# Context of two of eight key chunks as three float16 products, in a fused token-MLP, attention and expert-FFN kernel

**Trace summary.** The page is one execution under the profiler, slowest core; times in us unless marked ns, Lnnn a source line. Parts: engine busy times, 40 slices in busy tenths (PEclk is TensorE's granted clock), DMA queues, the critical chain, the costliest instruction groups (busy, mean ns, idle before and its releaser), DMA issues.

```text
span 342.1 us, 7276 instructions
## 1 busy us (share of the span) xinstructions
PE 332.7 (97%) x2122; PEld 139.0 (41%) x2122; DVE 264.3 (77%) x454; ACT 254.2 (74%) x495; POOL 153.7 (45%) x159
## 2 busy tenths in 40 slices
PE   6989999999999999999999999999999999999995
PEld 2424333333443434443434444434443434343553
DVE  7899958647676888787988798878888896846563
ACT  1268796668787979788787878787878787777772
POOL 4201321173645465647373737383647465613210
PEclk9999999999999999999999999999999999999998
DMA  5400230044343535454545453544454545544303
GB/s 178 146 27 3 45 81 0 2 92 136 89 117 95 122 89 145 103 131 115 131 92 154 92 153 90 145 101 130 90 152 94 152 92 144 124 131 137 86 0 92
DMA packets 76682, 35.02 MB, mean 102 GB/s; under 512 B 65686, under 2 KB 74456, under 8 KB 76536
## 3 DMA queue, kind: packets, MB, share of 16 engines
q1 hardware_dynamic: 74916, 32.13, 37.9%
q0 software_dynamic: 192, 2.25, 1.8%
q10 hardware_dynamic: 1556, 0.43, 0.5%
HBM read 2.74 MB, written 4.46 MB: 21 GB/s over the span
## 4 chain that ended last, share of the span: by engine, by line
PE 88%; DVE 8%; ACT 1%; issue 1%; DMA 0%; SPq 0%; DVEq 0%; ACTq 0%
PE ps_o L649 34%; PE ps_s L599 26%; PE ps_a L677 3%; PE ps_c L712 3%; PE ps_c L657 3%; PE ps_a L695 2%; PE ps_b L698 2%; PE ps_a L698 2%; PE ps_b L695 2%; PE ps_a L696 2%; PE ps_b L696 2%; PE ps_o L634 1%; PE ps_a L634 1%; DVE table L1104 1%; PE ps_s L787 1%
## 5 line engine op out<-in xcount | busy, mean ns | idle before, releaser
L907 ACT ACTIVATE probs<-ps_s 128x1024 f32<-128x1024 f32 x128 | 130.6, 1036 | 10.7 <-PE ps_s L599 8.3
L649 PE MATMUL ps_o<-probs,xn 128*64 128x512 f32 x512 | 118.0, 599 | 0.0
L599 PE MATMUL ps_s<-lo_hi,hi_lo 64*128 64x512 f16 x256 | 76.7, 378 | 0.0
L599 PE MATMUL ps_s<-hi_lo,lo_hi 64*128 64x512 f16 x256 | 75.8, 378 | 0.0
L505 POOL TENSOR_TENSOR lnstat<-lnstat,minus_half 128x8 f32<-128x8 f32 x31 | 60.9, 1964 | 2.4
L649 PEld LDWEIGHTS ps_o<-probs,xn 128*64 128x64 f32 x512 | 33.5, 136 | 66.7 <-issue 60.7
L1214 DVE SCALAR_TENSOR_TENSOR h_lo<-h_hi,h 128x512 f16<-128x512 f16 x56 | 46.1, 822 | 5.8
L511 POOL TENSOR_TENSOR hl<-xn,hl 128x512 f16<-128x512 f32 x16 | 18.6, 1160 | 68.2 <-DVE hl L1190 68.2
L599 PE MATMUL ps_s<-hi_lo 64*128 64x512 f16 x128 | 48.1, 376 | 0.0
L599 PE MATMUL ps_s<-lo_hi 64*128 64x512 f16 x128 | 48.1, 376 | 0.0
L1209 DVE TENSOR_SCALAR h_hi<-h 128x512 f16<-128x512 f32 x56 | 31.1, 555 | 16.4 <-ACT h L930 16.4
(11 more groups left out here) (207 smaller groups left out, 592.9 us busy)
## 6 DMA issues: line engine op xcount, KB each, us to landing
wsel<-table SPq DMA_DIRECT2D x56, 193.0 KB, 2.2
lo_hi<-hi_lo SPq DMA_DIRECT2D x32, 128.0 KB, 2.3
out_h<-y_out SPq DMA_DIRECT2D x15, 256.0 KB, 2.6
stage<-in_experts POOLq DMA_DIRECT2D x1, 2064.0 KB, 8.0
wide<-stage SPq DMA_DIRECT2D x8, 129.0 KB, 2.1
hi_lo<-hl SPq DMA_TRANSPOSE x16, 3.1
out_h<-y_out SPq DMA_DIRECT2D x4, 64.0 KB, 1.9
yn_t<-hl SPq DMA_TRANSPOSE x15, 3.1
```

The lines of the kernel that those rows point to most:

```text
L599: m = pe.matmul(ps_s[:, c % 2, f * HALF:(f + 1) * HALF], keys[f][:, c * P:(c + 1) * P], queries[f][:, f * HALF:(f + 1) * HALF], start=(n = ...
L649: m = pe.matmul(ps_o[f * D:(f + 1) * D, :], xn[:, q, c * D:(c + 1) * D], probs[:, c, f * HALF:(f + 1) * HALF], start=(c == 0), stop=(c == ...
L907: act.activation(probs[:, c, :], ps_s[:, c % 2, :], ACT.Exp, scale=float(D) ** -0.5, accum_out=denom[:, q, c:c + 1]).then_inc(s_exp, 1)
```

**Old kernel.**

| | before |
|---|---|
| device time, median of 3 | 344.13 us (344.11 to 344.51) |
| the profiled execution | 344.23 us, span 342.1 us, granted TensorE clock 0.997 |
| TensorE matmul busy | 332.7 us (97%) |
| VectorE busy | 264.3 us (77%) |
| ScalarE busy | 254.2 us (74%) |
| GpSimd busy | 153.7 us (45%) |
| chain that ended last | PE 88%, DVE 8%, ACT 1% |

**Computes.**

```python
def _L0_attn_ref(inputs):
    d_k = jnp.asarray(inputs.shape[-1], dtype=inputs.dtype)
    scores = jnp.einsum('bnd,bmd->bnm', inputs, inputs) / jnp.sqrt(d_k)
    weights = jax.nn.softmax(scores, axis=-1)
    context = jnp.einsum('bnm,bmd->bnd', weights, inputs)
    return context
...
h = _L0_tok_ref(x, ...)
h = h + _L0_attn_ref(_layernorm(h, axis=-1))
h = h + _L0_ffn_ref(_layernorm(h, axis=-1), ...)
```

**Change tried.** From batch 3 on, the context of key chunks 0 and 4 is formed as three float16 products (high x by high probs, low x by high probs, high x by low probs) in place of one float32 product. ScalarE copies the chunk's exponentials to float16, GpSimd subtracts that from the float32 exponentials to get the low part, and TensorE waits for GpSimd. The parts `hl` of the normed rows are read by the context as well, so they get two slots. The order of work on GpSimd and ScalarE gets the new steps at two places of a turn each.

```diff
+SPLIT_CHUNKS = (0, 4,)
+FIRST_SPLIT = 3
...
+        probs_part = [at("probs_part0", [P, 2, T], F16, 28 * T),
+                      at("probs_part1", [P, 2, T], F16, 24 * T)]
...
-        hl = sb("hl", [P, NT, 2 * D], F16)
+        hl = sb("hl", [P, 2, NT, 2 * D], F16)
...
+        def split(i, c):
+
+            return c in SPLIT_CHUNKS and not (isinstance(i, int) and i < FIRST_SPLIT)
+
+        def parts_before(i, c):
+            return len(SPLIT_CHUNKS) * (i - FIRST_SPLIT) + SPLIT_CHUNKS.index(c)
...
+            def probs_low(i, c):
+
+                wait(pool, s_p_hi, parts_before(i, c) + 1)
+                part = probs_part[SPLIT_CHUNKS.index(c)]
+                pool.tensor_tensor(part[:, 1, :], probs[:, c, :], part[:, 0, :], ALU.subtract).then_inc(s_p_lo, 1)
+
             def turn(i, q, has):
+                if split(i, 0):
+                    probs_low(i, 0)
                 if has(1) and not (isinstance(i, int) and i == 0):
                     low_x(i + 1, 1 - q)
                 if has(-4):
                     add_low(i - 4)
                 if has(-1):
                     rstd(1, n2, i - 1)
+                if split(i, 4):
+                    probs_low(i, 4)
+                if has(-1):
                     low_y(i - 1)
                 if has(2):
                     rstd(0, n1, i + 2)
...
+                    if split(i, c):
+                        context_split(i, q, c)
+                        continue
                     wait(pe, s_exp, 8 * i + c + 1)
                     for f in range(2):
                         m = pe.matmul(ps_o[f * D:(f + 1) * D, :], xn[:, q, c * D:(c + 1) * D],
                                       probs[:, c, f * HALF:(f + 1) * HALF], start=(c == 0), stop=(c == NT - 1))
                     m.then_inc(s_pv, 1)
+
+            def context_split(i, q, c):
+
+
+                wait(pe, s_p_lo, parts_before(i, c) + 1)
+                part = probs_part[SPLIT_CHUNKS.index(c)]
+                for n, (x_part, p_part) in enumerate(((0, 0), (1, 0), (0, 1))):
+                    for f in range(2):
+                        m = pe.matmul(ps_o[f * D:(f + 1) * D, :], hl[:, q, c, x_part * D:(x_part + 1) * D],
+                                      part[:, p_part, f * HALF:(f + 1) * HALF],
+                                      start=(c == 0 and n == 0), stop=(c == NT - 1 and n == 2))
+                m.then_inc(s_pv, 1)
...
+            def probs_high(i, c):
+
+                wait(act, s_exp, 8 * i + c + 1)
+                act.activation(probs_part[SPLIT_CHUNKS.index(c)][:, 0, :], probs[:, c, :], ACT.Identity).then_inc(s_p_hi, 1)
+
...
                 if has(0) and not begun:
                     exps(i, q, 0)
+                if split(i, 0):
+                    probs_high(i, 0)
                 if has(2) and not begun:
                     square(n1, xsq, i + 2)
...
                 if has(0):
                     exps(i, q, 2)
+                if split(i, 4):
+                    probs_high(i, 4)
                 if has(-3):
                     add_bo(i - 3, ps_c[:, :])
...
             def norm_x(b, q):
                 norm(0, n1, b, xn[:, q, :])
-                if not isinstance(b, int) or b >= 1:
-                    dve.wait_ge(s_hilo[1 - q], (b - 1 - (1 - q)) * 8 + 16)
-                dve.tensor_copy(hl[:, :, 0:D], tiles(xn[:, q, :])).then_inc(n1["hi"], 1)
+                wait(dve, s_hilo[q], (b - q) * 8)
+                wait(dve, s_pv, 8 * (b - 2) + SPLIT_CHUNKS[-1] + 1)
+                dve.tensor_copy(hl[:, q, :, 0:D], tiles(xn[:, q, :])).then_inc(n1["hi"], 1)
```

More of the change, by code:

```diff
@@ L236, in tower @@
         s_pv = sem("s_pv")
+        s_p_hi = sem("s_p_hi")
+        s_p_lo = sem("s_p_lo")
         s_ctx = sem("s_ctx")
@@ L378, in turned @@
                 sp.dma_start_transpose(hi_lo[:, q, :].rearrange("p (k t) -> p k t", t=P),
-                                       hl[:, :, :].rearrange("p k d -> p (k d)")).then_inc(s_hilo[q], 16)
+                                       hl[:, q, :, :].rearrange("p k d -> p (k d)")).then_inc(s_hilo[q], 16)
             def swap(b, q):
@@ L513, in low_x @@
             def low_x(b, q):
-                low(n1, xn[:, q, :], hl[:, :, 0:D], hl[:, :, D:2 * D], b)
+                low(n1, xn[:, q, :], hl[:, q, :, 0:D], hl[:, q, :, D:2 * D], b)
             def low_y(b):
```

**Predicted.** The prediction took TensorE to bound the kernel where the change acts. From the time before it took 5.1 us saved on TensorE and gave back 1 us for VectorE's loss, reaching 340.0 us, range 338.4 to 343.8.

**After the run.** Slower: a run takes 3.8% more time than it did.

| | before | after |
|---|---|---|
| device time, median | 344.12 us (343.94 to 344.51, 4 runs) | 357.35 us (357.13 to 357.94, 4 runs) |
| ratio of the times | | 1.0385 (95% interval 1.0367 to 1.0403) |
| a steady turn | 17.67 us | 18.75 us |

The change makes the kernel 13.2 us slower. The turns are the mean distance between GpSimd's low parts of yn from about 103 us on, over 11 turns before, (297.60 - 103.18) / 11, and over 10 after, (293.18 - 105.69) / 10. The granted clock is 1.00 in the steady stretch of both.

What follows compares the result with a forecast made beforehand.

Steps and rivals of the forecast that it cites:

- the hold: On VectorE while GpSimd subtracts: its float16 rest takes 1.53 us where one of the same shape takes 0.69 us.
- TensorE's saving: On TensorE's path: a split context chunk takes 0.70 us against 0.895 us, 26 x 0.195 = 5.1 us saved.
- ScalarE's copies beside the path: On ScalarE: two copies a turn, about 1 us each, fit into its gaps of 2.05 and 1.43 us.
- VectorE's loss and where it goes: VectorE loses 1 to 2 us more a turn, nearly all its idle time; TensorE gets 0.08 us a turn, 1 us in all.
- The rival: VectorE, blocked through 4.8 us more of GpSimd a turn, becomes the bound: some 0.2 us a turn, 346.7 us; slower, chance 0.16.

**Why the prediction was wrong.**

The forecast was 340.0 us; the kernel took 357.35 us. The main cause is that GpSimd's new subtractions hold operations of VectorE that other engines wait for: with a power of nearly the same length in each one's place, beside which those operations keep their length, the kernel took 343.35 us. The prediction had the hold, but neither its size nor what waits behind it.

**TensorE's saving: right in size.** The prediction had a split chunk at 0.70 us against 0.895 us and 5.1 us in all. The trace shows 0.68 us a chunk. With the two subtractions left out TensorE's busy time is 5.0 us below that of the kernel before, and the kernel took 340.7 us, 3.5 us less. With the parts formed but the context left in float32 it took 357.6 us (one run), so in the changed kernel none of this saving reaches the end.

**ScalarE's copies beside the path: right only while GpSimd does not wait for them.** The prediction laid them into gaps of 2.05 and 1.43 us. They take 1.12 us each, and the kernel without the subtractions contains them and is faster than before. In the changed kernel, though, GpSimd's subtraction of chunk 4 waits for its copy in every turn, 5.2 us in 11 turns.

**VectorE's loss and where it goes: the step that failed.** The prediction gave VectorE 1 to 2 us more a turn, said that its idle time would take nearly all of it, and handed TensorE 0.08 us a turn. In a steady turn VectorE's busy time rose from 15.16 to 17.54 us, by 2.4 us, and the turn from 17.67 to 18.75 us, by 1.1 us. Three things were missed. The prediction read the hold off an operation with a float16 result and counted on nothing else; in the trace after, float32 operations with two inputs in SBUF are held as well, xn, the normed rows for the attention, from 0.68 to 1.92 us, besides the cast of yn, the normed rows for the feed-forward network, from 0.43 to 2.16 us. The centring also grew, from 0.69 to 1.20 us, because it now meets GpSimd's subtraction of the means. Second, idle time was treated as a store that any hold can draw on, but a hold of VectorE is paid by what waits for the held operation: the cast of yn lets GpSimd, SyncE and the transpose of y go on, and the centring lets ScalarE and then TensorE go on. Third, the place of the subtraction in GpSimd's own order was put at nothing: the subtraction of chunk 4 stands ahead of the low part of yn, on which that transpose hangs.

Two smaller slips, on which the sum does not rest: the prediction calls 2.4 us for a subtraction twice 1.35 us, which is 2.7 us (the subtractions measured 2.1 to 2.6 us), and it explains 16 matmul records of 599 ns within 3.58 us by two halves side by side, though that makes 2.7 records at a time.

**The rival came nearer, at a fifth of the size.** The prediction named a VectorE blocked by GpSimd as the bound on the other side, with 0.2 us a turn and 346.7 us; the turn grew by 1.1 us, and with one chunk split it did so with VectorE not full.

Two runs show that the hold is the main cause. With a power over ten elements a partition in each subtraction's place, GpSimd is busy at the same points of its order for 1.96 us in the median in place of 2.43 us, yn and its cast keep 0.69 and 0.43 us, and the kernel took 343.35 us; with the subtractions it takes 357.35 us. Of these 14 us about 6 us, 13 turns of 0.47 us, could be the power's shorter time. With chunk 4 alone split, the subtraction takes 2.12 us, only 0.16 us more than the power, and the kernel took 357.2 us: there yn, begun 0.13 us behind the subtraction, takes 2.55 us, and GpSimd's low part of yn waits 1.18 us for the cast that follows it.

How the holds become time differs with what is split:

- With chunk 4 alone split, a closed loop sets the turn: GpSimd's low part of yn, SyncE's transpose of it, four lookups of weights, the transpose of y, GpSimd's add, the inverse deviation, the subtraction, the next low part. In the kernel before, it took 17.30 us in a turn where GpSimd waited for no one else between the add and the inverse deviation (209.97 to 227.27 us). GpSimd's piece of it, from the add to the low part, grew from 5.21 to 6.76 us. With one lookup taken from SyncE's queue as well, the kernel took 347.6 us.
- With both chunks split, VectorE's waits fall from 25.8 to 5.2 us in 200 us. Taking the same lookup away, or moving the transpose of y ahead of the lookups, gave 362.6 and 363.4 us, not less. By the trace of the changed kernel the loop through SyncE is not what holds the turn up there, since GpSimd, done with the inverse deviation, still waits 0.35 us or more for ScalarE's copy. The way round without a gap goes from the low part over the subtraction of chunk 0, the held xn, VectorE's sum, ScalarE's work and copy, and the subtraction of chunk 4 to the held cast and the next low part, 18.84 us in the turn from 218.14 to 236.98 us. No run tests this reading: each edit that shortened the loop also changed which operations meet.

The Trainium skill, SBUF — State Buffer, sections "SBUF: two separate sides" and "Who interferes with whom", says that a VectorE instruction with two SBUF inputs contends with a GpSimd instruction that reads SBUF, that casts and `tensor_scalar` can contend too when their operands meet the conditions, and that whoever issues first has the shared ports for its whole instruction. By that rule the trace agrees: the cast begun 0.41 us behind the subtraction ended 0.29 us after it. The second section's sentence that issue order decides who blocks fits the kernel with chunk 0 alone split: the centring took 0.82 us where it began 0.64 us ahead of the subtraction, and 2.64 us where it began 0.03 us behind it. The power differs from "whole instruction": yn, begun 0.13 us behind it, was not held, and here the measurement decides.

**What to carry to other kernels.**

Before work goes to an idle GpSimd, list VectorE's operations that will run beside it, count those with two SBUF inputs as well as the casts, and ask for each what waits for it; idle shares of either engine don't answer that. Follow a queue that serves several stages (here SyncE's) round a whole turn: a loop of 17.3 us beside a turn of 17.67 us has almost no room, though GpSimd was busy for only 45% of the time before. An edit that shortens one limit moves the moments at which the engines meet, so judge it by the turn and not by the piece that it shortened.

**What the runs showed of the hardware.**

- Not every GpSimd instruction that reads SBUF holds VectorE for its length: begun 0.13 us behind a 128x10 power of 1.95 us, yn took 0.69 us; begun 0.13 us behind a 128x1024 subtraction of 2.13 us, it took 2.55 us.
- A copy out of PSUM of 0.68 us kept its length beside a subtraction of 2.58 us that stretched xn to 2.02 us.
- The same program can run in two regimes within one execution: with chunk 0 alone split, turns of 17.10 us gave way to turns of 19.25 us, at the same clock, when the subtraction came to start 0.03 us ahead of the centring in place of 0.64 us behind it.
